# Two attention layers: the tail keys of a head pair laid side by side, transposed together, their values block diagonal in one product

## The chip, the cores and the metric

One NeuronCore of a Trainium2 chip runs the whole program in one launch. The metric is the device time of an execution in microseconds, median of several runs. TensorE (PE; its weight loads, PEld) multiplies and transposes into PSUM, VectorE (DVE), ScalarE (ACT) and GpSimd (POOL) compute, SyncE (SP) issues the transfers. POOL cannot reach PSUM. Everything in the two layers told of here is float32; a float32 product is recorded as two passes, two MATMUL entries, while a transpose is one.

## The reference

The program is a stack of eight layers on x of 4 batches x 256 rows x 128: four attentions and four expert layers in turn. The change touches the attention of layers 1 and 2. In both, the queries come from the batch's 256 rows, the keys and values from 256 rows of x and 64 rows of the context, 320 keys in all:

```python
# layer 1: 8 heads of 64; the context's keys are rotated (rope)
kv_x = xn @ Wkv; kv_l = ln @ Wkv            # xn: context, ln: rows of x
k_x = rope_rotate_k(k_x)
k = jnp.concatenate([k_x, k_l], axis=2); v = jnp.concatenate([v_x, v_l], axis=2)
attn = jax.nn.softmax(jnp.einsum('bhid,bhjd->bhij', q, k), axis=-1)
out = jnp.einsum('bhij,bhjd->bhid', attn, v) ... @ Wo
# layer 2: 16 heads of 64; context rows that the mask excludes get a large negative score
weight = jnp.where(full_mask[:, None, None, :], weight, neg)
weight = jax.nn.softmax(weight, axis=-1)
out = jnp.einsum('bhln,bhnd->bhld', weight, v) ... @ Wout
```

The order of the keys doesn't matter to the result, as long as scores, probabilities and values agree on it.

## The kernel before, in words

Class `Attention12` holds both layers. A batch has 256 queries (two query tiles, qt) and 320 keys, which the kernel orders as 256 rows of x (two chunks of 128) and then 64 context rows, the tail. Heads go in pairs j: 4 pairs a batch in layer 1, 8 in layer 2; a pair's two heads (hh) lie in partitions 0 to 63 and 64 to 127 of the projected queries and keys. So there are 16 pairs in layer 1 and 32 in layer 2.

For each batch, `pe_qk` projects keys (line 1448, 320 columns for a pair) and queries (line 1465); VectorE copies the keys out of PSUM (line 1601 in layer 2; lines 1598 and 1599 in layer 1, where the tail is multiplied with the cosines and lines 1605 and 1609 add the rotated part), ScalarE the queries (line 1555). `pe_v` (line 1485) projects the values, by chunks of keys and 512 columns: three products a batch in layer 1, six in layer 2, through two banks that ScalarE empties (line 1564). The tail's product has 64 result rows.

For each pair there is a step: `pe_scores` (line 1500) makes four score tiles, 128 queries x 320 keys each, in banks 0 to 3, tile m for query tile m // 2 and head m % 2. VectorE adds the mask to the tail's columns in layer 2 (line 1619) and takes the negated maxima of two tiles at once (line 1622). ScalarE makes the exponentials with their sums (line 1573, an ACTIVATE and a read of the accumulator each). VectorE takes reciprocals of two sums (line 1636) and scales two tiles (line 1639). TensorE then transposes each tile in three pieces: two of 128 keys (line 1516) and one of 64 (line 1517), 12 transposes a pair. ScalarE empties the two banks of the chunks (line 1581), VectorE the bank of the tails, 64 partitions x 512 (line 1628). The product with the values (line 1530) has three chunks for each of the two heads, six products, the heads writing partitions 0 to 63 and 64 to 127 of one bank; ScalarE empties it (line 1589). At the end of a batch, line 1546 multiplies with the output weights.

The order on each engine is written out by hand in `pe_attention12`, `act_attention12` and `dve_attention12`, as a software pipeline. TensorE: scores of pair j + 1, transposes of j, product of j - 1. In the last pair of a batch the next batch's keys and queries are projected in place of scores; then come the last transposes, the product of the last but one pair, the last product, the first scores of the next batch, the output product, and the next batch's values. ScalarE: exponentials of j + 1, eviction of the transposed chunks of j, of the product of j - 1. VectorE: maxima of j + 1, copy of the transposed tails of j, scaling of j + 1; in some steps it also does statistics and normalization for later stages (lines 189 to 217), which wait on POOL for the reciprocal roots (lines 201 and 204). The transposes of j wait until the transposed tiles of j - 1 are out of their banks (line 1506); the product waits for both evictions (lines 1523 and 1524).

POOL copies the batch's rows into the input tile (`pool_inputs`, lines 1431 and 1432); in layer 2's third batch it goes on to split the next layer's weights.

## Time and profile before

| what | value |
|---|---|
| time, median of 3 runs | 1133.93 us (1132.63 to 1135.32) |
| the profiled execution's own time | 1134.9 us |
| its span, first to last instruction | 1133.1 us |
| mean granted TensorE clock | 0.920 of full speed |
| busy: PE, PEld, DVE, ACT, POOL | 960.8, 719.0, 675.6, 486.2, 239.0 us |

The time holds the span and what lies around it. Busy time is an average over stages that have different limits, so the stages of the two layers are read by themselves: about 287 to 431 us for layer 1 and 476 to 726 us for layer 2. In a timeline, the first number is an instruction's start in us, the second its length; a bracket tells the idle time before it and who ended it. An instruction's length can reach into the next one's on the same engine, so what a group costs is read from start to start.

### The profile page before, as it was taken

To read this page: it belongs to the slowest core of one execution; us is meant where nothing else is said; L and a number is where in the kernel's file an instruction comes from. 1 tells how busy PE (TensorE), PEld (TensorE's weight loads), DVE (VectorE), ACT (ScalarE), POOL (GpSimd) and SP (SyncE) were. 2 spreads that over 40 slices of the span, in tenths; PEclk is the share of its full clock that TensorE was granted. 3 is DMA by queue.
4 is the path that set the end of the run, shared out by engine and by line. 5 is a ranking of instruction groups with operands and counts; after the bars stand their busy time and mean duration, and the time that the engine had idled before them with its cause. 6 is when DMAs were issued, how large, how long until landed. Compare 5 with 4: busy or idle time off the path is not lost.

```text
span 1133.1 us, 16996 instructions
## 1 busy us (share of the span) xinstructions
PE 960.8 (85%) x5887; PEld 719.0 (63%) x5894; DVE 675.6 (60%) x2619; ACT 486.2 (43%) x1179; POOL 239.0 (21%) x245
## 2 busy tenths in 40 slices
PE   3536558999999979889998798889898999987998
PEld 2323226999665558845564465678787788864896
DVE  3989896321666652277576849577814568146434
ACT  2454444534455535556664646423423043232321
POOL 4444561232000011210003100422133010111211
PEclk9676667999999989999999899989999899976999
DMA  7000000222000037640000000001012000000793
GB/s 275 19 1 1 1 1 12 83 75 103 1 1 1 1 129 225 227 165 1 1 1 1 1 1 1 1 1 56 1 57 75 1 20 8 13 29 13 252 331 112
DMA packets 30339, 64.99 MB, mean 57 GB/s; under 512 B 2728, under 2 KB 18992, under 8 KB 29360
## 3 DMA queue, kind: packets, MB, share of 16 engines
q1 hardware_dynamic: 28208, 59.69, 15.5%
q0 software_dynamic: 1024, 2.10, 0.6%
q10 hardware_dynamic: 1024, 2.14, 0.5%
q8 instruction: 47, 0.77, 0.3%
q14 instruction: 36, 0.29, 0.1%
HBM read 58.15 MB, written 5.77 MB: 56 GB/s over the span
## 4 chain that ended last, share of the span: by engine, by line
PE 60%; DVE 20%; issue 6%; ACT 5%; POOL 5%; DMA 4%; SPq 0%; POOLq 0%; DVEq 0%; ACTq 0%
PE ps L875 16%; PE ps L935 5%; PE ps L1530 5%; PE ps L1992 4%; PE ps L1500 3%; PE ps L1516 3%; DVE a_negmax L1622 3%; PE ps L1485 3%; PE ps L1448 2%; PE ps L1546 2%; PE ps L1190 2%; PE ps L1465 2%; PE ps L1349 2%; DVE a_probs L1639 2%; PE ps L523 2%
## 5 line engine op out<-in xcount | busy, mean ns | idle before, releaser
L1573 ACT ACTIVATE a_probs<-ps,a_negmax 128x320 f32<-128x320 f32 x192 | 99.3, 524 | 89.1 <-DVE a_negmax L1622 89.1
L1622 DVE TENSOR_REDUCE a_negmax<-ps 128x2 f32<-128x640 f32 x96 | 77.7, 822 | 26.9 <-PE ps L1500 19.8
L1500 PE MATMUL ps<-a_k,a_q 64*128 64x320 f32 x384 | 71.7, 481 | 22.6 <-ACT a_probs L1573 22.6
L1530 PE MATMUL ps<-a_probsT,a_v 128*64 128x256 f32 (+1 forms) x576 | 80.8, 398 | 4.9 <-ACT a_oT L1589 4.6
L2004 ACT ACTIVATE f_h<-ps,vecs_sb 128x512 f32<-128x512 f32 x64 | 44.1, 689 | 91.2 <-PE ps L875 91.0
L1516 PE MATMUL ps<-consts_sb,a_probs 128*128 128x128 f32 x384 | 71.0, 287 | 4.5 <-DVE a_probs L1639 2.1
L1639 DVE TENSOR_SCALAR a_probs<-a_probs,a_sums 128x320 f32<-128x320 f32 x192 | 66.9, 391 | 3.4
L1500 PEld LDWEIGHTS ps<-a_k,a_q 64*128 64x128 f32 x384 | 32.7, 191 | 55.3 <-ACT a_probs L1573 42.2
L201 POOL TENSOR_SCALAR r<-mv 128x4 f32<-128x4 f32 x16 | 3.2, 202 | 295.1 <-DVE mv L192 294.8
L1516 PEld LDWEIGHTS ps<-consts_sb,a_probs 128*128 128x128 f32 x384 | 47.7, 146 | 26.9 <-ACT a_probsT L1581 20.8
L2109 DVE SCALAR_TENSOR_TENSOR x_res<-ps,r_comb,x_res 128x128 f32<-128x128 f32 x64 | 18.0, 344 | 74.3 <-PE ps L1992 74.3
L1581 ACT ACTIVATE a_probsT<-ps 128x512 f32<-128x512 f32 x96 | 52.1, 601 | 21.4 <-PE ps L1517 21.4
L1530 PEld LDWEIGHTS ps<-a_probsT,a_v 128*64 128x64 f32 (+1 forms) x576 | 33.8, 136 | 41.9 <-issue 35.2
L935 PEld LDWEIGHTS ps<-wf_sb,f_h 128*128 128x128 f32 x512 | 59.5, 192 | 1.3
L935 PE MATMUL ps<-wf_sb,f_h 128*128 128x128 f32 x512 | 59.9, 275 | 0.0
L958 DVE SCALAR_TENSOR_TENSOR x_res<-ps,r_comb,x_res 128x128 f32<-128x128 f32 x64 | 18.0, 344 | 69.4 <-PE ps L935 65.2
L1992 PE MATMUL ps<-wf_sb,f_h 128*128 128x128 f32 x512 | 58.5, 275 | 0.0
L1992 PEld LDWEIGHTS ps<-wf_sb,f_h 128*128 128x128 f32 x512 | 58.0, 192 | 0.3
L945 ACT ACTIVATE f_h<-ps 128x512 f32<-128x512 f32 x64 | 37.2, 599 | 41.4 <-PE ps L875 37.9
L1517 PE MATMUL ps<-consts_sb,a_probs 128*64 128x128 f32 x192 | 53.8, 280 | 0.0
L875 PE MATMUL ps<-f_xT_low,f_w_high_r 128*128 128x512 f32 x128 | 52.7, 411 | 0.4 <-DVE a_probT L662 0.4
L875 PE MATMUL ps<-xhat_r,f_w_high_r 128*128 128x512 f32 x128 | 50.9, 398 | 0.0
(302 smaller groups left out, 2332.5 us busy)
## 6 DMA issues: line engine op xcount, KB each, us to landing
wf_sb<-wf_dram SPq DMA_DIRECT2D x24, 512.0 KB, 3.4
ws_sb<-wf_dram SPq DMA_DIRECT2D x16, 768.0 KB, 5.4
ws_sb<-wf_dram SPq DMA_DIRECT2D x22, 514.0 KB, 5.0
ws_sb<-ws_dram SPq DMA_DIRECT2D x4, 1024.0 KB, 6.3
wa_sb<-wf_dram SPq DMA_DIRECT2D x5, 768.0 KB, 6.4
routed_y<-wf_sb SPq DMA_DIRECT2D x8, 256.0 KB, 5.6
ws_sb<-ws_dram SPq DMA_DIRECT2D x4, 512.0 KB, 5.7
routed_x<-f_w_high SPq DMA_DIRECT2D x2, 704.0 KB, 11.8
```

Source lines behind the costliest of these rows:

```text
L875: mm = nc.tensor.matmul(out, w, x, start=(n == 0), stop=(n == len(passes) - 1))
L935: mm = k.nc.tensor.matmul(k.ps[:, 4 + u % 2, t * P:(t + 1) * P], k.h[:, u % 2, f, t * P:(t + 1) * P], w[:, F + f * P:F + (f + 1) * P], sta ...
L1500: k.nc.tensor.matmul(k.ps[:, m, 0:self.KEYS], k.aq[64 * hh:64 * hh + 64, j, qt * P:(qt + 1) * P], k.ak[64 * hh:64 * hh + 64, j, :], start= ...
L1516: k.nc.tensor.transpose(k.ps[:, 4 + hh, c * S + qt * P:c * S + (qt + 1) * P], prob[:, c * P:(c + 1) * P], const(k, "ident"))
L1517: mm = k.nc.tensor.transpose(k.ps[0:N, 6, hh * S + qt * P:hh * S + (qt + 1) * P], prob[:, S:self.KEYS], const(k, "ident"))
L1530: mm = k.nc.tensor.matmul(k.ps[64 * hh:64 * hh + 64, 7, 0:S], k.av[0:r, c, h * 64:(h + 1) * 64], k.apt[0:r, j % 2, hh, c, :], start=(c == ...
L1573: k.nc.scalar.activation(k.ap[:, slot, :], k.ps[:, m, 0:self.KEYS], ACT.Exp, bias=k.anm[:, slot:slot + 1], scale=1.0, accum_out=k.asm[:, s ...
L1581: k.nc.scalar.activation(k.apt[:, j % 2, hh, 0:2, :], k.ps[:, 4 + hh, :].rearrange("p (c q) -> p c q", c=2), ACT.Copy).then_inc(self.s_ta, 1)
L1622: v.tensor_reduce(k.anm[:, slot:slot + 2], k.ps[:, banks, 0:self.KEYS], AX, ALU.max, negate=True).then_inc(self.s_mx, 2)
L1639: v.tensor_scalar(k.ap[:, m, :], k.ap[:, m, :], k.asm[:, m:m + 1], None, ALU.mult).then_inc(self.s_pn, 1)
L1992: mm = k.nc.tensor.matmul(k.ps[:, 4 + d % 2, tt * P:(tt + 1) * P], h[:, half, f, tt * P:(tt + 1) * P], k.wf[:, e % 2, F + f * P:F + (f + 1 ...
L2004: m = a(k.h[:, half, f, :], src, ACT.Gelu, bias=v("up_b", 4 * FC, e * FC + f), scale=1.0)
```

## The change

The tail keys of a pair's second head move in front of its other keys, so that in the scores and probabilities of a query tile the order is: 256 keys of head 0, its 64 tail keys, the 64 tail keys of head 1, its 256 keys. The two tails are 128 neighbouring columns, and one transpose of 128 columns takes both, 10 transposes a pair. The transposed tails fill 128 partitions x 256, which VectorE copies in place of 64 x 512. The values of the tail lie block diagonal: head 0 of each pair in partitions 0 to 63 and its own 64 columns, head 1 in partitions 64 to 127 and its own, zeros elsewhere. One product of 128 x 128 values with 256 columns, first in the accumulation, takes both tails; the four products of the chunks follow on its halves, five products a pair. For that, `pe_v` makes the tail's values as two products that write the two halves of the partitions, ScalarE evicts them in two pieces, and POOL clears the tile of the tail's values once per layer. The keys of a pair are kept with the tail twice, in front for head 1 and behind for head 0: in layer 2 by one more copy of 64 x 64 for each pair, in layer 1 by adding the rotated part in two instructions. The mask's columns become those at the new places.

```diff
--- before.py
+++ after.py
@@ -1422,9 +1422,15 @@
 
         e.wait_ge(self.s_x, self.B0 + t // TB + 1)
 
+    def by_head(self, a):
+
+        return a.rearrange("p (j h d) -> p j h d", h=2, d=64)
+
     def pool_inputs(self, pool, b):
 
         k, gp = self.k, self.k.nc.gpsimd
+        if b == 0:
+            gp.memset(k.av[:, 2, 0:self.W], 0.0)
         self.norm.ready(pool, self.first + b // 2)
         wait(pool, self.s_k, self.K0 + self.NK * b)
         wait(pool, self.s_v, self.V0 + self.NV * b)
@@ -1481,9 +1487,20 @@
             self.before.downs_read(pe)
         for n, (c, g) in enumerate(self.vjobs):
             wait(pe, self.s_ve, self.V0 + self.NV * b + n - 1)
-            r = P if c < 2 else N
-            k.nc.tensor.matmul(k.ps[0:r, 4 + n % 2, :], k.at[:, c * P:c * P + r],
-                               self.w[:, self.v_at + g * 512:self.v_at + (g + 1) * 512], start=True, stop=True).then_inc(self.s_v, 1)
+            w = self.w[:, self.v_at + g * 512:self.v_at + (g + 1) * 512]
+            if c < 2:
+                mm = k.nc.tensor.matmul(k.ps[:, 4 + n % 2, :], k.at[:, c * P:(c + 1) * P], w, start=True, stop=True)
+            else:
+                for hh in range(2):
+                    mm = k.nc.tensor.matmul(k.ps[64 * hh:64 * hh + 64, 4 + n % 2, 0:256], k.at[:, S:self.KEYS],
+                                            self.by_head(w)[:, :, hh, :], start=True, stop=True)
+            mm.then_inc(self.s_v, 1)
+
+    def keys(self, hh, j):
+
+
+        a = self.k.ak[64 * hh:64 * hh + 64, j, :]
+        return a[:, 0:self.KEYS] if hh else a[:, N:]
 
     def pe_scores(self, pe, b, j):
 
@@ -1498,7 +1515,7 @@
             if hh == 0 and j:
                 wait(pe, self.s_e, 4 * g + m - 2)
             k.nc.tensor.matmul(k.ps[:, m, 0:self.KEYS], k.aq[64 * hh:64 * hh + 64, j, qt * P:(qt + 1) * P],
-                               k.ak[64 * hh:64 * hh + 64, j, :], start=True, stop=True).then_inc(self.s_s, 1)
+                               self.keys(hh, j), start=True, stop=True).then_inc(self.s_s, 1)
 
     def pe_transposes(self, pe, b, j):
 
@@ -1511,10 +1528,12 @@
         for m in range(4):
             qt, hh = m // 2, m % 2
             pe.wait_ge(self.s_pn, 4 * g + m + 1)
-            prob = k.ap[:, 4 * (j % 2) + m, :]
+            pair = k.ap[:, 4 * (j % 2) + 2 * qt:4 * (j % 2) + 2 * qt + 2, :].rearrange("p h n -> p (h n)")
             for c in range(2):
-                k.nc.tensor.transpose(k.ps[:, 4 + hh, c * S + qt * P:c * S + (qt + 1) * P], prob[:, c * P:(c + 1) * P], const(k, "ident"))
-            mm = k.nc.tensor.transpose(k.ps[0:N, 6, hh * S + qt * P:hh * S + (qt + 1) * P], prob[:, S:self.KEYS], const(k, "ident"))
+                at = hh * (S + P) + c * P
+                k.nc.tensor.transpose(k.ps[:, 4 + hh, c * S + qt * P:c * S + (qt + 1) * P], pair[:, at:at + P], const(k, "ident"))
+            if hh:
+                mm = k.nc.tensor.transpose(k.ps[:, 6, qt * P:(qt + 1) * P], pair[:, S:S + P], const(k, "ident"))
         mm.then_inc(self.s_t, 1)
 
     def pe_pv(self, pe, b, j):
@@ -1523,12 +1542,12 @@
         pe.wait_ge(self.s_ta, 2 * g + 2)
         pe.wait_ge(self.s_tb, g + 1)
         wait(pe, self.s_ot, g)
-        for c in range(3):
-            r = P if c < 2 else N
+        k.nc.tensor.matmul(k.ps[:, 7, 0:S], k.av[:, 2, j * P:(j + 1) * P], k.apt[:, j % 2, 4, :], start=True, stop=False)
+        for c in range(2):
             for hh in range(2):
                 h = 2 * j + hh
-                mm = k.nc.tensor.matmul(k.ps[64 * hh:64 * hh + 64, 7, 0:S], k.av[0:r, c, h * 64:(h + 1) * 64],
-                                        k.apt[0:r, j % 2, hh, c, :], start=(c == 0), stop=(c == 2))
+                mm = k.nc.tensor.matmul(k.ps[64 * hh:64 * hh + 64, 7, 0:S], k.av[:, c, h * 64:(h + 1) * 64],
+                                        k.apt[:, j % 2, 2 * hh + c, :], start=False, stop=(c == 1))
         mm.then_inc(self.s_pv, 1)
 
     def oT_read(self, e, b, j):
@@ -1560,8 +1579,15 @@
         k = self.k
         for n, (c, g) in enumerate(self.vjobs):
             act.wait_ge(self.s_v, self.V0 + self.NV * b + n + 1)
-            r = P if c < 2 else N
-            k.nc.scalar.activation(k.av[0:r, c, g * 512:(g + 1) * 512], k.ps[0:r, 4 + n % 2, :], ACT.Copy).then_inc(self.s_ve, 1)
+            av = k.av[:, c, g * 512:(g + 1) * 512]
+            if c < 2:
+                i = k.nc.scalar.activation(av, k.ps[:, 4 + n % 2, :], ACT.Copy)
+            else:
+                for hh in range(2):
+                    r = slice(64 * hh, 64 * hh + 64)
+                    i = k.nc.scalar.activation(self.by_head(av)[r, :, hh, :],
+                                               k.ps[r, 4 + n % 2, 0:256].rearrange("p (j d) -> p j d", d=64), ACT.Copy)
+            i.then_inc(self.s_ve, 1)
 
     def act_exps(self, act, b, j):
 
@@ -1578,7 +1604,7 @@
         k, g = self.k, self.G0 + self.NP * b + j
         act.wait_ge(self.s_t, g + 1)
         for hh in range(2):
-            k.nc.scalar.activation(k.apt[:, j % 2, hh, 0:2, :], k.ps[:, 4 + hh, :].rearrange("p (c q) -> p c q", c=2),
+            k.nc.scalar.activation(k.apt[:, j % 2, 2 * hh:2 * hh + 2, :], k.ps[:, 4 + hh, :].rearrange("p (c q) -> p c q", c=2),
                                    ACT.Copy).then_inc(self.s_ta, 1)
 
     def act_oT(self, act, b, j):
@@ -1595,18 +1621,20 @@
             bank = 2 * (j % 2) + 1
             dve.wait_ge(self.s_k, self.K0 + self.NK * b + j + 1)
             if self.layer == 1:
-                v.tensor_copy(k.ak[:, j, 0:S], k.ps[:, bank, 0:S])
-                v.tensor_tensor(k.ak[:, j, S:self.KEYS], k.ps[:, bank, S:self.KEYS], const(k, "cos1"), ALU.mult).then_inc(self.s_ke, 1)
+                v.tensor_copy(k.ak[:, j, N:self.KEYS], k.ps[:, bank, 0:S])
+                v.tensor_tensor(k.ak[:, j, self.KEYS:], k.ps[:, bank, S:self.KEYS], const(k, "cos1"), ALU.mult).then_inc(self.s_ke, 1)
             else:
-                v.tensor_copy(k.ak[:, j, :], k.ps[:, bank, 0:self.KEYS]).then_inc(self.s_ke, 1)
+                v.tensor_copy(k.ak[64:P, j, 0:N], k.ps[64:P, bank, S:self.KEYS])
+                v.tensor_copy(k.ak[:, j, N:], k.ps[:, bank, 0:self.KEYS]).then_inc(self.s_ke, 1)
         if self.layer == 1:
             bank = 2 * (NP % 2) + 1
             dve.wait_ge(self.s_k, self.K0 + self.NK * (b + 1))
             v.tensor_tensor(k.arot[:, :, :], k.ps[:, bank, 0:NP * N].rearrange("p (j n) -> p j n", n=N),
                             const(k, "sin1").unsqueeze(1).to_broadcast([P, NP, N]), ALU.mult).then_inc(self.s_ke, 1)
             dve.wait_ge(self.s_ke, self.K0 + self.NK * (b + 1))
-            kc = k.ak[:, 0:NP, S:self.KEYS]
-            v.tensor_tensor(kc, kc, k.arot[:, :, :], ALU.add).then_inc(self.s_rope, 1)
+            kc = k.ak[:, 0:NP, self.KEYS:]
+            v.tensor_tensor(k.ak[64:P, 0:NP, 0:N], kc[64:P], k.arot[64:P, :, :], ALU.add)
+            v.tensor_tensor(kc[0:64], kc[0:64], k.arot[0:64, :, :], ALU.add).then_inc(self.s_rope, 1)
 
     def dve_maxes(self, dve, b, j):
 
@@ -1615,7 +1643,7 @@
             banks = slice(2 * qt, 2 * qt + 2)
             dve.wait_ge(self.s_s, 4 * g + 2 * qt + 2)
             if self.layer == 2:
-                sc = k.ps[:, banks, S:self.KEYS]
+                sc = k.ps[:, banks, :].rearrange("p m n -> p (m n)")[:, S:S + 512].rearrange("p (m n) -> p m n", m=2)[:, :, 0:N]
                 v.tensor_tensor(sc, sc, k.maskf[:, b * N:(b + 1) * N].unsqueeze(1).to_broadcast([P, 2, N]), ALU.add).then_inc(self.s_mk, 1)
                 dve.wait_ge(self.s_mk, 2 * (g - self.G0) + qt + 1)
             slot = 4 * (j % 2) + 2 * qt
@@ -1625,7 +1653,7 @@
 
         k, g = self.k, self.G0 + self.NP * b + j
         dve.wait_ge(self.s_t, g + 1)
-        k.nc.vector.tensor_copy(k.apt[0:N, j % 2, :, 2, :], k.ps[0:N, 6, :].rearrange("p (h q) -> p h q", h=2)).then_inc(self.s_tb, 1)
+        k.nc.vector.tensor_copy(k.apt[:, j % 2, 4, :], k.ps[:, 6, 0:S]).then_inc(self.s_tb, 1)
 
     def dve_normal(self, dve, b, j):
 
@@ -2236,10 +2264,10 @@
     with ExitStack() as c3:
         s3 = lambda name, shape, dt=F32: c3.enter_context(nc.sbuf_tensor(name, shape, dt))
         k.aot = s3("a_oT", [P, 8, S])
-        k.apt = s3("a_probsT", [P, 2, 2, 3, S])
+        k.apt = s3("a_probsT", [P, 2, 5, S])
         k.at = s3("a_in", [P, S + N])
         k.aq = s3("a_q", [P, 8, S])
-        k.ak = s3("a_k", [P, 8, S + N])
+        k.ak = s3("a_k", [P, 8, S + 2 * N])
         k.av = s3("a_v", [P, 3, 8 * P])
         k.ap = s3("a_probs", [P, 8, S + N])
         k.arot = s3("a_rot", [P, 4, N])
```

## Rows read from the trace of the kernel before

**Rows 1.** The page, chain that ended last, by engine

```profile
PE 60%; DVE 20%; issue 6%; ACT 5%; POOL 5%; DMA 4%; SPq 0%; POOLq 0%; DVEq 0%; ACTq 0%
```

**Rows 2.** Stretches; busy us (and count) of PE, PEld, DVE, ACT, POOL, then granted clock

```profile
328.00:371.00 43.00, 40.70 (x253) 24.07 (x252) 29.56 (x83) 26.88 (x79) 2.31 (x6) 1.00 0.00 1
511.00:516.00 5.00, 3.53 (x26) 1.89 (x22) 4.62 (x14) 3.72 (x12) 1.06 (x3) 1.00 0.02 3
```

**Rows 3.** Timeline, a pair of layer 2, TensorE; start, length, engine, line, shapes

```profile
500.37 0.27 PE L1517 MATMUL ps<-consts_sb,a_probs 128*64 128x128 f32 x1
500.70 0.27 PE L1517 MATMUL ps<-consts_sb,a_probs 128*64 128x128 f32 x1
500.90 1.66 PE L1530 MATMUL ps<-a_probsT,a_v 128*64 128x256 f32 x12
501.91 0.20 PEld L1530 LDWEIGHTS ps<-a_probsT,a_v 64*64 64x64 f32 x4 [0.38 <-issue]
502.49 1.35 PE L1500 MATMUL ps<-a_k,a_q 64*128 64x320 f32 x8
503.87 0.20 PEld L1516 LDWEIGHTS ps<-consts_sb,a_probs 128*128 128x128 f32 x2 [0.54 <-ACT a_probsT L1581]
```

**Rows 4.** The same stretch, VectorE and ScalarE

```profile
500.86 0.82 DVE L1622 TENSOR_REDUCE a_negmax<-ps 128x2 f32<-128x640 f32 x1
501.60 0.67 DVE L1628 COPY a_probsT<-ps 64x512 f32<-64x512 f32 x1
502.65 0.20 ACT L1573 ACTIVATION_READ_ACCUMULATOR a_probs<-ps,a_negmax 128x1 f32 x1
502.98 0.16 DVE L1636 RECIPROCAL a_sums<-a_sums 128x2 f32<-128x2 f32 x1
505.30 0.82 DVE L1622 TENSOR_REDUCE a_negmax<-ps 128x2 f32<-128x640 f32 x1
```

**Rows 5.** Timeline of layer 1, ScalarE and VectorE

```profile
310.29 0.21 ACT L1573 ACTIVATION_READ_ACCUMULATOR a_probs<-ps,a_negmax 128x1 f32 x1
310.53 0.17 DVE L1636 RECIPROCAL a_sums<-a_sums 128x2 f32<-128x2 f32 x1
```

**Rows 6.** Line 1598 by itself (ns min/median/max); line 1599 in the chain of waits

```profile
L1598 DVE COPY a_k<-ps x16: 411/425/426, 288.1 to 377.7; 128x256 f32<-128x256 f32 x16
...
290.85 0.14 DVE a_k L1599
```

**Rows 7.** Timeline of TensorE, border of two batches, layer 2

```profile
528.12 1.03 PE L1465 MATMUL ps<-a_in,wa_sb 128*128 128x256 f32 x4
528.99 0.70 PE L1448 MATMUL ps<-a_in,wa_sb 128*128 128x320 f32 x2
539.30 1.66 PE L1530 MATMUL ps<-a_probsT,a_v 128*64 128x256 f32 x12 [0.57 <-ACT a_oT L1589]
```

**Rows 8.** Timeline of TensorE, value product and next scores, layer 2

```profile
546.28 5.56 PE L1485 MATMUL ps<-wa_sb,a_in 128*128 128x512 f32 x12
551.77 1.35 PE L1500 MATMUL ps<-a_k,a_q 64*128 64x320 f32 x8
```

**Rows 9.** Third batch of layer 2: timeline, then the chain of waits

```profile
618.70 8.38 DVE L217 TENSOR_SCALAR xhat<-x_res,mv,r 128x128 f32<-128x128 f32 x4
629.49 2.51 PE L1500 MATMUL ps<-a_k,a_q 64*128 64x320 f32 x8 [8.51 <-ACT a_probs L1573]
...
642.33 0.37 PE ps L1516 x2
```

**Rows 10.** Waits of layer 2: who for whom, us, times, longest

```profile
PEld ps L1448 <- DVE a_k L1601: 3.2, 8, 0.6
```

**Rows 11.** Timeline, start of both layers, POOL and TensorE

```profile
280.27 0.23 POOL L1432 COPY a_in<-c1T 128x64 f32<-128x64 f32 x1
286.88 0.70 PE L1448 MATMUL ps<-a_in,wa_sb 128*128 128x320 f32 x2
...
474.51 0.40 POOL L1431 COPY a_in<-xT 128x256 f32<-128x256 f32 x1 [7.56 <-ACT xT L237]
```

## The prediction

> **What bounds the kernel now.** I read the page first: TensorE's work makes up 60% of the chain that ended last, VectorE's 20% [rows 1]. So one engine's work is not the limit everywhere, and the question is which wait ends last in the two stages that the change touches. These are the attention of layer 1 (16 head pairs, from about 287 us) and that of layer 2 (32 pairs, up to about 726 us). The table of stretches shows the first kind: in one batch of layer 1 TensorE is busy for 40.70 of 43 us and VectorE for 29.56 [rows 2]. The other kind shows in the timeline of one pair of layer 2. VectorE works without a pause there: the second maximum of a pair ends at 500.86 + 0.82 = 501.69, the next pair's at 505.30 + 0.82 = 506.12, a period of 4.43 us [rows 4]. TensorE runs close behind it: it stops only before the transposes, until ScalarE has emptied their banks [rows 3]. A step of layer 2 is thus led by softmax, with 0.1 to 0.2 us of slack on TensorE (its scores hold it from 502.49 to 503.87, 1.38 us, where four rounds of 0.27 and a change of shape, 0.15, are due; both prices below).
>
> **Transposes, four fewer of 64 columns, two more of 128.** The transposes stream evenly: three of them (two wide, one narrow) take 500.70 - 500.37 = 0.33 us, 0.11 each, whether 128 or 64 columns are loaded [rows 3]. Before there are 12 a pair, afterwards 10: 0.22 us less on TensorE.
>
> The Trainium skill, TensorEngine Tiling (Array Packing), Tiling Modes, says that a change of tiling mode drains the engine, and counts 64 columns as a mode of their own. By that rule, each narrow transpose among wide ones would cost two drains, and their removal would give several tenths more a pair. The even 0.11 above shows no such drain, so the measured 0.22 stands.
>
> **Product with the values.** Six products, two passes each, become five. That invites the sum "two passes of twelve less, 0.4 us". The rows refuse it: the two heads write different halves of the partitions and run side by side. Twelve passes of 256 columns take 502.49 - 500.90 = 1.59 us up to the next operation [rows 3], while four full-width passes, one after another, take 528.99 - 528.12 = 0.86 [rows 7], 0.216 each. Six rounds of 0.216 are 1.30; so both heads go in one round, the tails too. The block-diagonal tail needs two full rounds in place of two half-filled ones: nothing won in streaming. What goes is a refill. Between the last transpose and the first pass lie 0.20 us where 0.11 are due: a change of the array's shape costs 0.09. Four rounds then last until the tail's weight load, 501.91 - 500.90 = 1.01, in place of 0.86 [rows 3]: 0.15, so the first round after a change is another 0.06 slower. Before there are three changes per pair (transposes to halves, halves to tail, tail to scores); afterwards two, as a full-width tail follows full-width transposes without one. That is one change, 0.15 us, with 0 and 0.25 as ends (0 if accumulating halves onto a full-width product costs as much as the change saved). One pair then needs 0.37 us less of TensorE.
>
> **Copy of the transposed tails.** 64 x 512 takes 0.67 us [rows 4]; the nearest row for 128 x 256 is the key copy from PSUM, 0.425 [rows 6]: 0.25 us less of VectorE a pair. In a softmax-led step I don't count this in full, since another wait is next. ScalarE reads its last sum of the pair until 502.65 + 0.20 = 502.85, and VectorE's second reciprocal starts at 502.98 [rows 4]. Where VectorE does wait for that sum, the reciprocal follows 0.03 us after it: 310.29 + 0.21 = 310.50, then 310.53 [rows 5]. So the reciprocal can move from 502.98 to 502.88 and no further: a step gains 0.10 us, and 0.15 becomes VectorE waiting for ScalarE. The end values are 0.10 and 0.25.
>
> **Values of the tail keys.** In each batch the tail's value product (two passes of 512 columns, 0.43 each) becomes four passes of 256 for two halves of the partitions, which go side by side as above: two rounds, 0.43 instead of 0.86, with the same two shape changes. In layer 2 there are two such products a batch (12 passes from 546.28 to 551.77 [rows 8]), but the second waits for ScalarE to empty its bank, so I take 0.60 of 0.86. The scores that follow lead the chain. Ends: 0, if the rows gathered in pieces of 64 break the pairing, and 0.43 per product. ScalarE's eviction, now in two halves, costs it some 0.1 us, under the score product and maximum that come next (1.35 + 0.82 us [rows 8, 4]); without that cover it would be 1.2 us in all.
>
> **What is added.** Layer 2 copies the second head's tail keys once more, 32 times, 64 x 64 from PSUM. The nearest row is the 128 x 64 product at 0.14 us on the chain [rows 6]; bounds 0 and 0.25. TensorE waits for these copies in 8 places, two a batch, 3.2 us together [rows 10]; elsewhere query projections lie between two keys. I charge one added copy a batch, 0.15. In layer 1 the addition of the rotated part becomes two of at most 0.42 us; they stand before the copy of the tails on VectorE, which only the batch's last product needs, and TensorE idles for 0.57 us before that product anyway, until ScalarE has evicted the one before (a batch border of layer 2; layer 1 has the same order) [rows 7]; without that cover, 4 x 0.42 = 1.7 us. POOL clears the value tile once per layer, before its first input copy. A 128 x 256 copy takes it 0.40 us, so clearing 1024 columns takes at most 1.6; it was idle for 7.56 us just there in layer 2 [rows 11]. In layer 1 its copies are done at 280.5 and TensorE begins with the keys at 286.9 [rows 11]. Cost nothing; 2.4 us with no cover at all. The masks, maxima, exponentials and score products keep their shapes; only their places change. No DMA is added or moved.
>
> **The sum.** By batch, following the chain:
> - Value products: layer 1, 4 x 0.43; layer 2, 4 x 0.60. Together 4.1.
> - TensorE-led steps (transposes, product): two per batch in layer 1; in layer 2 the last step before the projections in three batches, and four in the third batch, where VectorE first loses 8.38 us beside POOL and the chain then runs through TensorE: its transposes follow the scores with no wait, 0.37 us for the first two [rows 9]. (8 + 3 + 4) x 0.37 = 5.6.
> - Softmax-led steps of layer 2: 5 in each of three batches, 15 x 0.10 = 1.5.
> - End of each batch: the last transposes 0.22, the product behind them 0.15: 8 x 0.37 = 3.0. The last product starts from a stand, behind an eviction [rows 7], has two changes before and after, and saves nothing.
> - Key copies: 4 x 0.15 = 0.6 back.
>
> 4.1 + 5.6 + 1.5 + 3.0 - 0.6 = 13.6 us. What follows each layer waits for its end, so I let all of it through. The profiled execution took 1134.9 us for its span of 1133.1, 1.0 above the median of 1133.93; 1134.9 - 13.6 = 1121.3, and on the median's footing **1120.3 us**.
>
> **Rivals.** *A, the short copy pays in full*: ScalarE's sums are ready in time, a softmax-led step gains 0.25, 15 x 0.15 = 2.3 us more: 1118.0. For it: VectorE has no other idle time. Against it: the 0.13 us between the sum's end and the reciprocal [rows 4].
>
> *B, only the transposes pay*: the halves don't pair with a full-width start or with gathered weights. Value products 0, steps 15 x 0.22 = 3.3, ends 8 x 0.22 = 1.8, softmax steps 1.5, copies 0.6 back: 6.0 us, 1127.9. For it: no row shows a full-width product accumulated on by halves. Against it: the halves themselves pair in all 48 pairs.
>
> *C, slower, by the clock*: TensorE works some 3.9 us (4.43 less 0.15 of slack and 0.37) of a 4.33 us step in layer 2, and the granted clock falls to its lower level, 1.2 GHz. After 8.51 us of idling the eight score passes took 2.51 us [rows 9] in place of 1.35 [rows 3]; a step would be bound by 2 x 3.9 = 7.8 us, 3.5 more than forecast. Four steps eat the gain of 13.6; ten of the 28 steps of layer 2 would give 1155. Against it: the granted clock is 1.00, the level of 2.4 GHz, in a stretch of layer 2 in which TensorE already waits more than that, busy for 3.53 of 5 us [rows 2].
>
> On this the Trainium skill, TensorE: Matmul & The Clock Gate, Why this matters for your kernels, warns of idle gaps between bursts of matmuls. The fall after the 8.51 us is as it says; the gaps to come are of some tenths.
>
> *D, the third batch of layer 2 falls otherwise*: VectorE's scaling and normalization there run beside POOL's conversions of weights, and four operations take 8.38 us [rows 9], 2.1 each. POOL's start hangs on VectorE's own statistics, which lie one copy of the tails, 0.25 us of work, ahead; so the two meet nearly as before. One operation more or less behind POOL makes 1118.2 or 1122.4, inside the forecast's range. That the layers' ends wait for something else, so that no gain comes through, I leave at 0.04.
>
> **How the numbers follow.** Forecast, with D inside, 0.60; A 0.12; B 0.18; C 0.06; no gain to speak of, 0.04. Runs of the kernel before spread by 1135.32 - 1132.63 us, so 0.2% (2.3 us) is about what can be told from no change. Faster: 0.60 + 0.12 + 0.18 = 0.90; same 0.04; slower 0.06. The range takes in A with D's 2.1 at the low end (1115.9), and B up to its value at the high end (1128); C, the case without gain, and little else lie outside.
>
> **What would show it.** Right: 480 transposes where 576 were, 0.11 apart; the products of one pair 1.53 us from the last transpose's end to the next scores (1.68 before); the copy of the tails near 0.43; VectorE idle before the second reciprocal, behind ScalarE, in most pairs of layer 2, and steps of 4.33 us there; value products of a batch of layer 2 near 4.9 us. Wrong: a gap of 0.2 us or more before the first half product, a period of 4.2 or 4.43 us, half-product passes starting one after another in the value product, or the lower clock within the pairs.

## The result and the profile after

The changed kernel took 1120.95 us (median of 4 runs, 1118.60 to 1126.04) beside 1134.62 for the kernel before on the same chip (4 runs, 1132.63 to 1138.96): a ratio of 0.9886, 95% interval 0.9851 to 0.9921, so faster by more than the 0.2% that count. Two later groups gave 0.9883 (0.9853 to 0.9912) and 0.9904 (0.9879 to 0.9928). The forecast was 1120.3.

The total agrees better than its terms do. Whole times of one kernel differ by several us, also in stages that the change does not touch: in the profiled executions layer 1 began at 286.88 us before and at 290.31 after, and in two of the experiments below at 282.53 (copy_two) and 287.44 (copy_eight). TensorE's mean granted clock until then was 0.81, 0.79, 0.81 and 0.83, so the clock alone does not explain the order; the cause is open. So the terms are read from each layer's own stretch, from the start of its first key product to the start of the last pass of its output product, both from the timeline of TensorE:

| | before | after | after, two more executions |
|---|---|---|---|
| layer 1 | 131.90 | 125.63 | 125.61, 125.76 |
| layer 2 | 244.44 | 239.34 | 239.10, 239.33 |

Layer 1 gained 6.3 us (6.2 forecast) and layer 2 gained 5.1 (7.4 forecast). Together that is 11.4 us where 13.6 was forecast. The medians differ by 13.7 us here, by 13.3 and 11.0 in the two later groups; what is above 11.4 lies outside these two stretches, in unchanged stages and their scatter.

The page's chain by engine answers to [rows 1]; ScalarE's part has grown from 5 to 9%:

```profile
PE 58%; DVE 19%; ACT 9%; issue 5%; POOL 5%; DMA 3%; SPq 0%; DVEq 0%; ACTq 0%; POOLq 0%
```

Timeline of TensorE in a pair of layer 2, answering to [rows 3]:

```profile
500.73 0.65 PE L1534 MATMUL ps<-consts_sb,a_probs 128*128 128x128 f32 x4 [0.17 <-ACT a_probsT L1607]
...
501.76 0.27 PE L1536 MATMUL ps<-consts_sb,a_probs 128*128 128x128 f32 x1
501.87 0.60 PE L1545 MATMUL ps<-a_probsT,a_v 128*128 128x256 f32 x2
502.40 1.08 PE L1549 MATMUL ps<-a_probsT,a_v 128*64 128x256 f32 x8
503.41 1.49 PE L1517 MATMUL ps<-a_k,a_q 64*128 64x320 f32 x8
```

The full-width product follows the last transpose after 0.11 us, with no gap. From that transpose's due end (501.76 + 0.11) to the scores are 503.41 - 501.87 = 1.54 us; 1.53 was forecast, 1.68 stood before. There are 480 transposes where 576 were.

The same pair on VectorE and ScalarE, answering to [rows 4]:

```profile
497.71 0.82 DVE L1650 TENSOR_REDUCE a_negmax<-ps 128x2 f32<-128x640 f32 x1
...
502.06 0.82 DVE L1650 TENSOR_REDUCE a_negmax<-ps 128x2 f32<-128x640 f32 x1
502.80 0.41 DVE L1656 COPY a_probsT<-ps 128x256 f32<-128x256 f32 x1
...
503.32 0.68 DVE L1667 TENSOR_SCALAR a_probs<-a_probs,a_sums 128x320 f32<-128x320 f32 x2
...
503.84 0.20 ACT L1599 ACTIVATION_READ_ACCUMULATOR a_probs<-ps,a_negmax 128x1 f32 x1
...
504.07 0.17 DVE L1664 RECIPROCAL a_sums<-a_sums 128x2 f32<-128x2 f32 x1
```

The period is 502.06 - 497.71 = 4.35 us (4.43 before, 4.33 forecast). The copy takes 0.41, and the second reciprocal starts 0.03 us behind ScalarE's last sum (503.84 + 0.20 = 504.04, then 504.07). The forecast's sign of a wait that took the place of VectorE's work is there. From the first scaling to the second reciprocal pass 0.75 us, where 502.98 - 502.38 = 0.60 passed before (the first scaling began at 502.38).

The last keys of a batch of layer 2, VectorE and the weight loads that wait for it:

```profile
530.05 0.23 DVE L1627 COPY a_k<-ps 64x64 f32<-64x64 f32 x1 [0.67 <-PE ps L1454]
530.29 0.49 DVE L1628 COPY a_k<-ps 128x320 f32<-128x320 f32 x1
530.81 0.23 DVE L1627 COPY a_k<-ps 64x64 f32<-64x64 f32 x1
530.83 0.30 PEld L1454 LDWEIGHTS ps<-a_in,wa_sb 128*128 128x128 f32 x2 [0.80 <-DVE a_k L1628]
531.05 0.49 DVE L1628 COPY a_k<-ps 128x320 f32<-128x320 f32 x1
531.60 0.30 PEld L1454 LDWEIGHTS ps<-a_in,wa_sb 128*128 128x128 f32 x2 [0.47 <-DVE a_k L1628]
```

Here a key costs VectorE 530.81 - 530.05 = 0.76 us, and its product 0.54. A batch's sixteen key passes, first to last start, took 7.81 to 7.91 us before and take 8.27 to 8.38 now, 0.46 more each time.

Value product of a batch of layer 2, TensorE and ScalarE, answering to [rows 8]:

```profile
542.52 3.69 PE L1492 MATMUL ps<-wa_sb,a_in 128*128 128x512 f32 x8
...
546.15 1.41 PE L1495 MATMUL ps<-wa_sb,a_in 128*64 128x256 f32 x8
546.85 1.56 ACT L1588 ACTIVATE a_v<-ps 64x256 f32<-64x256 f32 x4
546.90 0.20 PEld L1495 LDWEIGHTS ps<-wa_sb,a_in 128*64 128x64 f32 x4 [0.56 <-ACT a_v L1584]
547.49 1.35 PE L1517 MATMUL ps<-a_k,a_q 64*128 64x320 f32 x8
```

To the scores: 547.49 - 542.52 = 4.97 us, before 551.77 - 546.28 = 5.49. The 0.52 are less than the 0.60 taken, because the second tail product waits for ScalarE (the bracket at 546.90).

Third batch, answering to [rows 9]:

```profile
612.67 8.38 DVE L217 TENSOR_SCALAR xhat<-x_res,mv,r 128x128 f32<-128x128 f32 x4
...
623.46 2.51 PE L1517 MATMUL ps<-a_k,a_q 64*128 64x320 f32 x8 [8.66 <-ACT a_probs L1599]
```

Four operations beside POOL, 8.38 us, as before: rival D did not happen.

The clock, in the last batch of layer 1 (stretch of 12 us; the number behind the five engines is the granted clock), first the kernel before, then the changed one, then the experiment v_wide:

```profile
400.00:412.00 12.00, 9.08 (x48) 5.32 (x45) 9.02 (x27) 7.01 (x22) 4.11 (x4) 0.72 0.68 234
```

```profile
400.00:412.00 12.00, 8.63 (x49) 5.49 (x49) 7.86 (x22) 8.36 (x25) 4.10 (x4) 0.86 0.71 241
```

```profile
400.00:412.00 12.00, 9.54 (x48) 5.99 (x48) 7.73 (x21) 8.18 (x25) 4.10 (x4) 0.72 0.70 243
```

At 0.72, 0.86 and 0.72 the changed kernel works less of this stretch at 1.2 GHz than the other two. From the layer's last maximum to its output it took 11.52 us before, 10.00 after and 10.59 in v_wide. The forecast had no such term in its sum.

Within the pairs of layer 2, the changed kernel:

```profile
508.00:513.00 5.00, 3.43 (x22) 2.09 (x24) 4.55 (x13) 4.10 (x14) 0.72 (x3) 1.00 0.00 0
```

The granted clock is 1.00, the level of 2.4 GHz.

**The account of layer 2.** From the end of one pair's second maximum to the end of the next pair's, all steps of the layer can be listed (the forecast's steps ahead of the projections are counted in the borders, where the order of the engines puts them):

| part | before to after | gain, us | forecast |
|---|---|---|---|
| first keys to first maximum | 12.38 to 12.92 | -0.54 | -0.15 |
| first step of a batch (value products) | 8.72, 11.23, 10.44, 11.86 to 8.20, 10.35, 9.57, 11.34 | 2.79 | 2.40 |
| 24 steps inside batches | mostly 4.44 to 4.35 | 2.32 | 2.98 |
| 3 borders, end of the last batch | 17.46, 17.46, 17.53, 11.60 to 17.31, 17.67, 17.31, 11.25 | 0.51 | 2.59 - 0.45 |

They add up to the 5.1 us. In the first steps 4 x 0.52 = 2.1 are the value products. The 0.7 above that, in the second and third batch, is not the change's work. Once in each of these two executions VectorE stood still for 0.46 us between a mask and its maximum, where 0.10 is usual; first before, then after:

```profile
554.54 0.82 DVE L1622 TENSOR_REDUCE a_negmax<-ps 128x2 f32<-128x640 f32 x1 [0.46 <-DVE ps L1619]
```

```profile
593.64 0.82 DVE L1650 TENSOR_REDUCE a_negmax<-ps 128x2 f32<-128x640 f32 x1 [0.46 <-DVE ps L1647]
```

Before, that ends the second batch's first step, which takes 11.23 us while its scores start 10.88 us after the pair's before. In the changed kernel it falls at the border ahead of the third batch (17.67), and the step behind it is shorter by as much (9.57, while the scores stand 9.92 apart, as in the experiment keys_late, which has no such stop). So it cost layer 2 some 0.35 us before and nothing after; why VectorE stops there is open. With it and the key copies (0.46 in each border) counted apart, borders and ends gained 0.51 + 0.35 + 1.38 = 2.24, where 2.59 was forecast.

### The profile page after: what moved, and what is told of

The parts are those of the page before. It is cut to its first block, busy times and chain, and to the rows that moved or that the text cites. A ratio compares the mean times of both kernels' runs of the same rounds, so it can differ in the third digit from the quotient of the medians.

```text
span 1123.9 us, 16717 instructions
## 1 busy us (share of the span) xinstructions
PE 945.7 (84%) x5726; PEld 713.7 (64%) x5726; DVE 672.9 (60%) x2655; ACT 487.1 (43%) x1191; POOL 240.1 (21%) x247
## 4 chain that ended last, share of the span: by engine, by line
PE 58%; DVE 19%; ACT 9%; issue 5%; POOL 5%; DMA 3%; SPq 0%; DVEq 0%; ACTq 0%; POOLq 0%
PE ps L875 16%; ACT a_probs L1599 5%; PE ps L935 5%; PE ps L2020 5%; PE ps L1349 3%; PE ps L1190 3%; DVE a_negmax L1650 2%; PE ps L1549 2%; PE ps L1454 2%; PE ps L1565 2%; PE ps L1517 2%; PE ps L1534 2%; PE ps L1471 2%; DVE xhat L217 2%; PE ps L1492 2%
## 5 line engine op out<-in xcount | busy, mean ns | idle before, releaser
L1534 PE MATMUL ps<-consts_sb,a_probs 128*128 128x128 f32 x384 | 60.7, 288 | 6.4 <-ACT a_probsT L1607 5.4
L1534 PEld LDWEIGHTS ps<-consts_sb,a_probs 128*128 128x128 f32 x384 | 45.1, 147 | 28.7 <-ACT a_probsT L1607 23.0
L1549 PE MATMUL ps<-a_probsT,a_v 128*64 128x256 f32 x384 | 52.0, 392 | 0.0
L875 PE MATMUL ps<-xhat_r,wf_sb_r 128*128 128x512 f32 x128 | 50.6, 395 | 0.0
L601 ACT ACTIVATE a_ex<-a_sc,a_nb 128x64 f32<-128x64 f32 x128 | 31.4, 334 | 27.3 <-DVE a_nb L641 18.4
```

The source lines that it names most:

```text
L875: mm = nc.tensor.matmul(out, w, x, start=(n == 0), stop=(n == len(passes) - 1))
L1534: k.nc.tensor.transpose(k.ps[:, 4 + hh, c * S + qt * P:c * S + (qt + 1) * P], pair[:, at:at + P], const(k, "ident"))
L1549: mm = k.nc.tensor.matmul(k.ps[64 * hh:64 * hh + 64, 7, 0:S], k.av[:, c, h * 64:(h + 1) * 64], k.apt[:, j % 2, 2 * hh + c, :], start=False ...
```

## The experiments

Each row gives the two layers' stretches as above, and the ratio to the kernel before with its interval.

| kernel | layer 1 | layer 2 | median, us | ratio |
|---|---|---|---|---|
| again | 125.61 | 239.10 | 1122.86 | 0.9883 (0.9853 to 0.9912) |
| keys_late | 125.77 | 237.08 | 1120.12 | 0.9853 (0.9821 to 0.9885) |
| v_merged | 125.56 | 236.85 | 1123.40 | 0.9881 (0.9852 to 0.9910) |
| both | 125.42 | 236.27 | 1119.68 | 0.9842 (0.9811 to 0.9873) |
| tail_last | 126.94 | 240.43 | 1126.28 | 0.9937 (0.9913 to 0.9962) |
| v_wide | 128.05 | 240.18 | 1124.57 | 0.9914 (0.9882 to 0.9946) |
| tr_twice | 128.38 | 241.49 | 1128.10 | 0.9937 (0.9916 to 0.9957) |
| copy_two | 125.70 | 239.29 | 1122.36 | 0.9898 (0.9877 to 0.9919) |
| again2 | 125.76 | 239.33 | 1122.92 | 0.9904 (0.9879 to 0.9928) |
| copy_eight | 127.24 | 246.53 | 1132.02 | 0.9976 (0.9956 to 0.9997) |
| both2 | 125.75 | 236.08 | 1122.19 | 0.9907 (0.9875 to 0.9940) |
| three | 123.99 | 233.90 | 1115.46 | 0.9826 (0.9796 to 0.9856) |

**again** is the changed kernel itself.

> The changed kernel once more, as the footing for the three others of this group. Both theories: attention of layer 1 near 125.6 us and of layer 2 near 239.3 us from the first key product to the last output product; time 1118 to 1126 us.

It came out so, and the layers' stretches repeat within 0.25 us.

**keys_late**, one added key copy a batch:

```
...
-                v.tensor_copy(k.ak[64:P, j, 0:N], k.ps[64:P, bank, S:self.KEYS])
                 v.tensor_copy(k.ak[:, j, N:], k.ps[:, bank, 0:self.KEYS]).then_inc(self.s_ke, 1)
+        if self.layer == 2:
+            dve.wait_ge(self.s_ke, self.K0 + self.NK * (b + 1))
+            v.tensor_copy(k.ak[64:P, 0:NP, 0:N], k.ak[64:P, 0:NP, self.KEYS:]).then_inc(self.s_rope, 1)
```

The scores of the next batch wait for this copy.

> In layer 2 the second head's tail keys are copied once a batch (64 x 512, from SBUF, behind the last key) instead of once a key. Theory: the last four keys of a batch have no queries between them and are paced by VectorE, 0.25 + 0.51 = 0.76 us a key; without the small copies a batch's sixteen key products take 7.9 us from first to last start again in place of 8.3 to 8.4, 0.46 less, layer 2 takes 239.3 - 1.9 = 237.4 us, and the one late copy (0.4 to 0.7 us) lies under the last transposes. Rival, one small copy a batch is on the path, as forecast: 0.15 a batch, 238.7 us. Second rival, the late copy pushes the copy of the last tails and the product behind it: 239.0 us or more.

Layer 2 took 237.08 us, and a batch's key passes 7.81 to 7.91. The theory holds: all of the 0.46 comes from the small copies, three times what was charged. (The layer gained 0.2 to 0.4 us more than 4 x 0.46, in a step of the third batch at the lower clock, 5.11 us for 5.54 to 5.68.) Timeline of VectorE and the weight loads, same place as above:

```profile
526.68 1.03 DVE L1626 COPY a_k<-ps 128x320 f32<-128x320 f32 x2 [0.91 <-PE ps L1454]
...
527.77 0.30 PEld L1454 LDWEIGHTS ps<-a_in,wa_sb 128*128 128x128 f32 x2 [0.24 <-DVE a_k L1626]
...
529.14 0.42 DVE L1629 COPY a_k<-a_k 64x512 f32<-64x512 f32 x1
...
529.70 0.42 DVE L1657 COPY a_probsT<-ps 128x256 f32<-128x256 f32 x1
```

The late copy lies between the last key and the copy of the tails, under the transposes; the second rival falls. It moves 64 x 512 from SBUF in 0.42 us; the same shape from PSUM took 0.67 [rows 4]. The Trainium skill, VectorE: DVE Perf Modes, Why PSUM operands drop a tier, holds fp32 with an operand in PSUM to the slowest mode, because the faster one takes two read ports and PSUM has one; the two rows point the same way.

**v_merged**, both tail value products in one bank:

```
-        self.vjobs = [(c, g) for c in range(3) for g in range(self.NP // 4)]
+        self.vjobs = [(c, g) for c in range(2) for g in range(self.NP // 4)] + [(2, 0)]
...
-                                            self.by_head(w)[:, :, hh, :], start=True, stop=True)
+                for gg in range(self.NP // 4):
...
+                        mm = k.nc.tensor.matmul(k.ps[64 * hh:64 * hh + 64, 4 + n % 2, gg * 256:(gg + 1) * 256], k.at[:, S:self.KEYS],
+                                                w[:, :, hh, :], start=True, stop=True)
```

> In layer 2 both tail value products of a batch go to one PSUM bank and are evicted together, two reads of 64 x 512 instead of four of 64 x 256. Theory: the second tail product no longer waits for ScalarE to empty a bank; the twelve value passes to the next scores take 4.7 us in place of 4.97, layer 2 takes 239.3 - 4 x 0.25 = 238.3 us. Rival: the wait only moves to the first tail product, or the exponentials of the next pair are late instead; layer 2 stays within 0.2 us of 239.3.

Layer 2 took 236.85 us, less than expected. Timeline of the value products:

```profile
546.54 1.08 PE L1497 MATMUL ps<-wa_sb,a_in 128*64 128x256 f32 x8
...
547.56 1.35 PE L1519 MATMUL ps<-a_k,a_q 64*128 64x320 f32 x8
547.68 1.20 ACT L1590 ACTIVATE a_v<-ps 64x512 f32<-64x512 f32 x2 [0.43 <-PE ps L1497]
```

The four rounds take 547.56 - 546.54 = 1.02 us, where 547.49 - 546.15 = 1.34 stood: 0.32 a batch, and each batch's first step is shorter by just that (10.35 to 10.03 in the second). That is 1.3 us. The other 0.9 came from one step of the third batch, 5.54 us to 4.66, which TensorE can begin at the lower clock: over its first 4 us the granted clock was 0.76 in **again** and 0.98 here. In **both** the same step took 5.44. So that part belongs to the clock and not to the edit.

**both** and **both2**, the two edits together:

> Both edits, late key copies and one bank for the tail values. Theory: they add, as they lie in different stretches of a batch: layer 2 takes 239.3 - 1.9 - 1.0 = 236.4 us, the time is 2.9 us below the changed kernel's. Rivals as for the two alone: 238 us or more, and less than 1 us below.

> Late key copies and one bank for the tail values, once more, beside the changed kernel itself: layer 1 125.4 to 125.6 us, layer 2 236.3 us, time 2.9 to 3.2 us below the changed kernel's median. Rival, the gain in layer 2 is lost behind it: no difference.

The layers add up as expected, 3.0 and 3.2 us less than the changed kernel beside it. In whole times it was 3.2 us less in one group and 0.7 in the other, within the scatter of the other stages: the gain is shown in layer 2, not in the total.

**tail_last**, the full-width tail product behind the halves:

```
-        k.nc.tensor.matmul(k.ps[:, 7, 0:S], k.av[:, 2, j * P:(j + 1) * P], k.apt[:, j % 2, 4, :], start=True, stop=False)
...
+        mm = k.nc.tensor.matmul(k.ps[:, 7, 0:S], k.av[:, 2, j * P:(j + 1) * P], k.apt[:, j % 2, 4, :], start=False, stop=True)
```

> The full-width tail product comes last of the five, behind the halves, instead of first. The same passes, but three changes of the array's shape a pair again instead of two (full transposes to halves, halves to tail, tail to scores). Theory, a change costs 0.15 us: the products of a pair take 1.69 us to the next scores in place of 1.54; layer 1 takes 12 x 0.15 = 1.8 us more than its 125.6, layer 2 11 x 0.15 = 1.6 us more than its 239.1 to 239.3, and the steps led by softmax keep their 4.35 us. Rival, the change saved in the forecast was none (the gain of the products came from something else, or halves accumulated on a full product cost as much): 1.54 us stays, both layers within 0.3 us.

Timeline of TensorE in a pair of layer 2:

```profile
562.40 0.27 PE L1536 MATMUL ps<-consts_sb,a_probs 128*128 128x128 f32 x1
562.60 1.08 PE L1548 MATMUL ps<-a_probsT,a_v 128*64 128x256 f32 x8
563.61 0.70 PE L1550 MATMUL ps<-a_probsT,a_v 128*128 128x256 f32 x2
564.24 0.81 PE L1517 MATMUL ps<-a_k,a_q 64*128 64x320 f32 x4
```

Each change now stands by itself: 562.60 - 562.40 is 0.20 where a transpose takes 0.11, and two full passes take 564.24 - 563.61 = 0.63 where 0.43 are due. From the last transpose to the scores it is 564.24 - 562.51 = 1.73, so one change of shape more costs 0.2 us (0.15 forecast). The borders grew by 0.20 to 0.25 and the steps of 4.35 stayed. Layer 1 took 1.3 and layer 2 1.1 to 1.3 us more, less than the 1.8 and 1.6 expected, since inside the batches hardly any step grew. What the order of the five products is worth to a pair is shown. That a switch between full width and halves costs time agrees with the Trainium skill, TensorEngine Tiling (Array Packing), Tiling Modes, where a change of mode drains the engine; that section has no price, and the rows of before show no such cost at single 64-column transposes among wide ones [rows 3].

**v_wide**, value products of the tails over all columns again:

```
-                    mm = k.nc.tensor.matmul(k.ps[64 * hh:64 * hh + 64, 4 + n % 2, 0:256], k.at[:, S:self.KEYS],
-                                            self.by_head(w)[:, :, hh, :], start=True, stop=True)
+                    mm = k.nc.tensor.matmul(k.ps[64 * hh:64 * hh + 64, 4 + n % 2, :], k.at[:, S:self.KEYS], w, start=True, stop=True)
...
```

> The tail value products compute all 512 columns for either half of the partitions again, and ScalarE picks each head's columns when it reads them; the block-diagonal layout stays. Theory, four passes of 256 side by side save one product's half of two passes: layer 1 takes 4 x 0.42 = 1.7 us more (127.3), layer 2 4 x 0.52 = 2.1 us more (241.3), the value products of a batch of layer 2 take 5.5 us to the scores again. Rival, the gain at that place came from ScalarE's evictions or elsewhere: less than 0.2 us a batch.

The first steps of layer 1 went from 5.08, 6.00, 5.56, 6.98 back to 5.50, 6.43, 5.99, 7.41: 0.43 each, the theory's size. In layer 2 they went from 8.20, 10.35, 9.57, 11.35 to 8.72, 10.88, 10.09, 11.87, again 0.53 each, and the value products took 5.49 us to the scores; yet the layer took 0.9 to 1.1 us more and not 2.1. In the third and fourth batch the 0.5 was given back one or two steps later (5.54 to 4.91 and 5.17 to 4.72), in the steps after TensorE's long idle time, which it begins at the lower clock. The first of them starts later against that stretch: its granted clock over the first 4 us is 0.92, where **again** has 0.76. In layer 1 the reverse was seen, as the row above shows: a granted clock of 0.72 for 0.86, and 0.6 us more from the last maximum to the output (10.00 to 10.59), where the edit has no part.

**tr_twice**, each tail transpose issued twice:

```
-                mm = k.nc.tensor.transpose(k.ps[:, 6, qt * P:(qt + 1) * P], pair[:, S:S + P], const(k, "ident"))
+                for again in range(2):
+                    mm = k.nc.tensor.transpose(k.ps[:, 6, qt * P:(qt + 1) * P], pair[:, S:S + P], const(k, "ident"))
```

> Each tail transpose is issued twice, so twelve of 128 columns a pair again, everything else as changed. Theory, 0.11 us each, on the path only in the steps and batch ends led by TensorE: layer 1 takes 12 x 0.22 = 2.6 us more (128.2), layer 2 11 x 0.22 = 2.4 us more (241.6), the steps led by softmax stay at 4.35 us. Rival, the transposes are on the path in every pair of layer 2: 32 x 0.22 = 7.0 us more (246.2). Second rival, hidden behind ScalarE's evictions everywhere: within 0.5 us.

Layer 1 took 2.8 and layer 2 took 2.2 to 2.4 us more, near the theory's sums, but in part by luck. The borders of layer 2 grew by 0.43 (a step and an end, 0.22 each) and its end by 0.21, and the steps of 4.35 stayed; in the third batch only the step at the lower clock grew (5.54 to 6.15). In layer 1 the borders grew by 0.44, 0.47 and 0.22, but from the last maximum to the output it was 1.2 us more, where 0.44 are due: the granted clock over 397 to 412 us was 0.77, where **again** has 0.89.

**copy_two** and **copy_eight**, the tails' copy in two pieces of 128 columns (shown) and in eight of 32:

```
-        k.nc.vector.tensor_copy(k.apt[:, j % 2, 4, :], k.ps[:, 6, 0:S]).then_inc(self.s_tb, 1)
+        for i in range(2):
+            c = k.nc.vector.tensor_copy(k.apt[:, j % 2, 4, i * 128:(i + 1) * 128], k.ps[:, 6, i * 128:(i + 1) * 128])
+        c.then_inc(self.s_tb, 1)
```

> VectorE copies the transposed tails in two pieces of 128 columns, some 0.13 to 0.16 us more a pair. Theory, in the steps led by softmax VectorE already waits about 0.13 us for ScalarE's last sum and the longer copy only fills that: the period stays within 4.35 to 4.38 us, layer 2 within 0.5 us of 239.2, layer 1 unchanged. Rival A, VectorE itself sets the period: 15 or more steps x 0.14 = 2.1 us or more.

> VectorE copies the transposed tails in eight pieces of 32 columns. In two pieces the copy took 0.06 to 0.07 us more up to the next operation, so eight are estimated at 7 x 0.065 = 0.45 us more a pair. Theory, VectorE has 0.16 us of slack behind ScalarE's last sum (0.76 us from the first scaling to the second reciprocal, 0.60 where nothing is waited for) and leads again once that is used up: the period becomes 4.35 + 0.45 - 0.16 = 4.64 us, layer 2 some 25 x 0.29 = 7 us longer (246 us). Rival A, VectorE led before too and the wait was none: 4.80 us, 250 us. Second rival, ScalarE leads by far more than the wait shows: 4.35 us stays.

Timeline of VectorE, first two pieces, then eight:

```profile
546.25 0.48 DVE L1657 COPY a_probsT<-ps 128x128 f32<-128x128 f32 x2
...
546.84 0.68 DVE L1669 TENSOR_SCALAR a_probs<-a_probs,a_sums 128x320 f32<-128x320 f32 x2
547.53 0.17 DVE L1666 RECIPROCAL a_sums<-a_sums 128x2 f32<-128x2 f32 x1
```

```profile
559.86 0.82 DVE L1650 TENSOR_REDUCE a_negmax<-ps 128x2 f32<-128x640 f32 x1
560.60 0.86 DVE L1657 COPY a_probsT<-ps 128x32 f32<-128x32 f32 x8
...
561.57 0.68 DVE L1669 TENSOR_SCALAR a_probs<-a_probs,a_sums 128x320 f32<-128x320 f32 x2
562.16 0.16 DVE L1666 RECIPROCAL a_sums<-a_sums 128x2 f32<-128x2 f32 x1
...
564.48 0.82 DVE L1650 TENSOR_REDUCE a_negmax<-ps 128x2 f32<-128x640 f32 x1
```

In two pieces the copy costs 0.06 us more and the distance from scaling to reciprocal shrinks by as much, 0.75 to 0.69: absorbed, the period is 4.35. In eight pieces the distance is 562.16 - 561.57 = 0.59, VectorE's own pace, and the period 564.48 - 559.86 = 4.62, where 4.64 was expected. So 0.16 us of VectorE's saving became a wait for ScalarE, and rival A falls.

**three**, both edits, and a batch's last product goes to another bank:

```
+        last = j == self.NP - 1
+        if not last:
+            wait(pe, self.s_ot, g)
+        out = k.ps[:, 4 if last else 7, 0:S]
...
```

> As the one before, and a batch's last value product goes to bank 4, which ScalarE has just emptied, so that it doesn't wait for the eviction of the product before it. Theory, TensorE's 0.57 us of idling at each batch end goes, and the chain leads through it: 8 x 0.5 = 4 us less, layer 1 near 123.5 us, layer 2 near 234.3 us. Rival, the output products then wait for ScalarE's two evictions in its place: within 0.5 us of the two-edit version in either layer.

Timeline of TensorE at a batch's end, answering to the idle 0.57 us of [rows 7]:

```profile
529.48 1.08 PE L1553 MATMUL ps<-a_probsT,a_v 128*64 128x256 f32 x8
530.50 0.70 PE L1549 MATMUL ps<-a_probsT,a_v 128*128 128x256 f32 x2
```

The next product starts where the four rounds end, 1.02 us on. The borders are 0.61 us shorter in both layers (13.94 to 13.33, 16.85 to 16.23). Layer 1 took 123.99 and layer 2 took 233.90 us, 7.2 less than the changed kernel beside it, and its time was 1115.46 to 1122.92: the intervals of the ratios do not touch. Its median is the lowest here. In one pair of layer 2 its granted clock fell (0.79 over 505 to 513 us), and that step took 5.58 us where **both2** took 5.37.

## Why the prediction was right, and where its terms were off

- **Transposes and product**: 0.11 a transpose, 1.54 us for a pair's products, no gap before the full-width start: right, and shown by tr_twice and tail_last. Rival B falls with tail_last and v_wide.
- **Softmax-led steps**: 4.35 us, the rest a wait for ScalarE: right, and shown by copy_two and copy_eight.
- **Value products**: 0.42 a batch in layer 1 (0.43 forecast), 0.52 in layer 2 (0.60). The wait for ScalarE between the two tail products was named, and 0.08 too little was put down for it; v_merged took 0.32 off by removing it.
- **Key copies**: the step that failed. "I charge one added copy a batch, 0.15": it was 0.46, 1.9 us in all against 0.6. [rows 10] count weight loads that wait in two places a batch. Before, only the first of them held up the products too (the next pass started 0.48 us behind the one before it, where 0.27 is due). With 0.76 us of copies a key against 0.54 of products VectorE sets the pace and both count: the products go on 0.24 us later at the first, another 0.12 later at the second, and the pass behind that follows after 0.38 in place of 0.27. Where an engine paces, each copy added there counts, at 0.25 us from start to start.
- **TensorE-led steps**: the four in the third batch of layer 2 were none. Those steps lasted 4.44 us before, but for one of 6.10 at the lower clock, and so were led by softmax: "its transposes follow the scores with no wait" showed only that TensorE was late for a moment. In layer 1 the two steps inside each batch gained 1.1 us in all, where 3.0 stood in the sum; several stop at 3.89 us, also with the transposes doubled, and that floor was not in it. Its three borders and its end gained 3.4 (0.71, 0.74, 0.46 and 1.52), where 1.5 stood, since the order of the engines puts two pairs' transposes and two products behind a batch's last maximum, 2 x 0.37 = 0.74.
- **What was to cost nothing**: POOL clears the tile in 0.94 us in layer 2 and then stands idle for 4.54; layer 1 takes 11.52 us from its first keys to the end of its first pair's maxima before and after, with the added rotation in it: right.
- **The clock**: rival C falls; the row shows full clock within the pairs. But layer 1's agreement is partly luck, since the errors of its places cancel and some 0.6 to 0.8 of its 6.3 us is less work at the lower level in its end: 0.6 judged by v_wide, 0.8 by what is left of the 1.52 there without 0.74.

The errors of layer 2 (1.3 for the key copies, 0.7 for the steps, 0.35 for borders and ends, 0.3 for the value products) make up its missing 2.3 us, less the 0.35 of VectorE's stop.

## What to carry to other kernels

Cost an added operation where its engine sets the pace, copy by copy, even if elsewhere it is hidden; then look whether it can be done once, later, under another engine's work. A shorter operation on the leading engine is worth only the distance to the next wait, which splitting that operation into pieces measures directly. Compare stages by their own stretches in the trace when whole times scatter by as much as the terms.

## What was not expected of the hardware

A gain just ahead of a long idle time of TensorE can vanish behind it: in v_wide 0.5 us ahead of the idling came back as 0.6 and 0.45 us less in the first steps after it, worked at the lower clock, while steps of the same work took between 4.66 and 6.03 us in these executions. Their length follows the granted clock over the step's first 4 us: 0.98 with 4.66 us (v_merged), 0.92 with 4.91 (v_wide), 0.76 with 5.54 (again), 0.62 with 6.03 (three). What decides how such a stretch falls was not tried. And the change from halves back to full width cost 0.2 us a pair in tail_last, about half as the gap ahead of it and half as a slower first pass (0.32 us in place of 0.22).
